# Moving the first and the last list of a listed graph layer, and one pair of gathers

**Profiler page.** How to read it: one execution, slowest core, us unless ns; L and a number is a source line. 1 busy time by engine, 2 the same in 40 slices (tenths; PEclk the granted TensorE clock), 3 DMA queues, 4 the chain that set the end, 5 groups by cost and what they waited for, 6 DMA issues and landing times.

```text
span 227.8 us, 6552 instructions; the slowest of 8 cores (220.2 to 227.8 us)
## 1 busy us (share of the span) xinstructions
PE 190.3 (84%) x2540; PEld 163.3 (72%) x2540; DVE 180.8 (79%) x525; ACT 147.0 (65%) x302; POOL 116.1 (51%) x119
## 2 busy tenths in 40 slices
PE   0976994665998889995899999997979959999960
PEld 0312684554887779995699999997969959999640
DVE  3449790999359889999999999998869986779740
ACT  2378692295894008972587988886868847899210
POOL 8108560087881245488667866578545680222200
PEclk9999999566569999999999999999999988999976
DMA  6999999976999806998899999999999999410010
GB/s 143 284 324 329 324 346 213 403 246 190 290 292 334 328 12 190 320 351 338 218 357 299 323 332 326 323 339 326 315 322 321 341 323 319 166 43 4 0 40 25
DMA packets 8055, 58.78 MB, mean 258 GB/s; under 512 B 1387, under 2 KB 1644, under 8 KB 3485
## 3 DMA queue, kind: packets, MB, share of 16 engines
q0 software_dynamic: 5520, 40.96, 53.9%
q1 hardware_dynamic: 2482, 17.18, 23.9%
q10 hardware_dynamic: 18, 0.18, 0.4%
HBM read 62.01 MB, written 0.33 MB: 274 GB/s over the span
## 4 chain that ended last, share of the span: by engine, by line
PE 50%; DVE 22%; DMA 15%; issue 7%; SPq 2%; ACT 0%; ACTq 0%; DVEq 0%
PE psum L546 25%; DMA ring<-at_own 15%; PE psum L527 12%; DVE junk L969 5%; DVE masked_own L822 5%; PE psum L555 4%; PE psum L430 3%; DVE row_hot L880 2%; PE psum L419 2%; SPq L369 1%; PE psum L407 1%; PE psum L615 1%; DVE stats L805 1%; DVE listed L907 1%; DVE column_hot L872 1%
## 5 line engine op out<-in xcount | busy, mean ns | idle before, releaser
L713 ACT ACTIVATE masked<-psum 125x500 fp8e4<-125x500 f32 x150 | 83.6, 595 | 21.4 <-PE psum L527 17.0
L546 PE MATMUL psum<-first,masked 125*128 125x129 f16 (+1 forms) x1200 | 93.5, 221 | 0.0
L969 DVE SCALAR_TENSOR_TENSOR junk<-raw 125x1250 fp8e4<-125x1250 f32 x60 | 89.2, 1515 | 3.0 <-DMA raw<-adj_rows,half_index 2.9
L546 PEld LDWEIGHTS psum<-first,masked 125*128 125x128 fp8e4 x1200 | 75.0, 98 | 0.5 <-ACT masked L713 0.4
L527 PE MATMUL psum<-moving,raw 128*128 128x125 bf16 x600 | 58.2, 220 | 8.7 <-issue 5.6
L1202 POOL DMA_INDIRECT raw<-adj_rows,half_index x30 | 42.9, 1430 | 21.0 <-PE psum L527 10.6
L527 PEld LDWEIGHTS psum<-moving,raw 128*128 128x128 bf16 x600 | 42.4, 102 | 11.4 <-issue 6.4
L430 PE MATMUL psum<-first,masked_own 125*128 125x128 f16 (+1 forms) x400 | 35.0, 249 | 1.4 <-DVE masked_own L822 0.8
L430 PEld LDWEIGHTS psum<-first,masked_own 125*128 125x128 fp8e4 x400 | 30.3, 114 | 6.7 <-issue 3.9
L419 PE MATMUL psum<-raw 96*128 96x512 bf16 (+1 forms) x80 | 23.5, 393 | 11.9 <-DVE masked_own L822 11.7
L822 DVE SCALAR_TENSOR_TENSOR masked_own<-ring,psum 125x625 fp8e4<-125x625 f32 x25 | 19.5, 805 | 10.6 <-DMA ring<-at_own 5.8
(11 more groups left out here) (146 smaller groups left out, 203.2 us busy)
## 6 DMA issues: line engine op xcount, KB each, us to landing
ring<-at_own SPq DMA_DIRECT2D x5, 1562.5 KB, 22.8
raw<-at_own SPq DMA_DIRECT2D x2, 1562.5 KB, 27.4
x_all<-x_nodes SPq DMA_DIRECT2D x4, 640.0 KB, 19.3
at_keep<-at_own SPq DMA_DIRECT2D x1, 1562.5 KB, 13.0
raw<-y_t SPq DMA_DIRECT2D x1, 625.0 KB, 6.0
raw<-adj_rows,half_index POOLq DMA_INDIRECT x30, 15.6
x<-h_own SPq DMA_DIRECT2D x1, 320.0 KB, 41.6
ring<-y_nodes SPq DMA_DIRECT2D x1, 320.0 KB, 4.6
```

Source lines behind the costliest of these rows:

```text
L546: last = nc.tensor.matmul(sums_of(g)[:, 0:width], masked[0:ROWS, n % MASKED, b * G:b * G + P], first[0:ROWS, j, cols], start=j == 0 and wi ...
L713: nc.scalar.activation(masked[0:ROWS, n % MASKED, 0:GROUP], bank_of("group", n)[0:ROWS, 0:GROUP], ACT.Relu, saturate=False).then_inc(maske ...
L969: nc.vector.scalar_tensor_tensor(out=junk[0:G, k % 2 * PART:(k % 2 + 1) * PART], in0=entries, scalar=1.0, in1=entries, op0=ALU.is_equal, o ...
```

**Starting point.**

- time, median of 3 runs: 230.69 us (229.65 to 231.2)
- time of the profiled execution: 229.59 us
- span of its slowest core (core 4): 227.8 us
- spans of the 8 cores: 220.2 to 227.8 us
- busy: TensorE matmul, VectorE, ScalarE, GpSimd: 84%, 79%, 65%, 51%
- moved by DMA: 58.78 MB, mean 258 GB/s
- chain of waits: TensorE 50%, VectorE 22%, DMA 15%, issue 7%

**Reference program.**

```python
h = jnp.maximum(_layernorm(x, axis=-1), 0.0)
# first layer: adjacency masked by equal labels, rows normalised
adj1 = adj * (y @ y.T)
adj1 = adj1 / jnp.maximum(jnp.sum(jnp.abs(adj1), axis=1, keepdims=True), 1e-12)
x = x + 0.9 * (adj1 @ h) + 0.1 * h0
# second layer
h = jnp.maximum(_layernorm(x, axis=-1), 0.0)
support = jnp.concatenate([h, adj @ h], axis=1)
x = x + jax.nn.relu(support @ weight + bias)
```

**Change tried.** The first list's steps on VectorE stand directly behind mask 14 (before: behind masks 16 and 18), and TensorE packs it ahead of own sum 10; the table SUMS_FIRST is changed for tiles 16 and 17. For the last list, the numbers and places are copied out of PSUM in the new `keep_places` where `hot_part(2)` stood; `hot_part(2)`, `hot_rows(2)` and `finish_list(2)` stand in VectorE's groups 2, 3 and 6, and TensorE packs that list at the start of group 5, into a free part of group 5's sum bank. The second layer's own part waits for `hot_read` and no longer for the last list. GpSimd issues the two raw gathers of group 1 behind strip 7 (before: behind strip 9 and the node gather of group 2).

```diff
+    LAST_LIST_IN = 5
-    SUMS_FIRST = {..., 15: 5, 16: 8, 17: 13, 18: 14}
+    SUMS_FIRST = {..., 15: 5, 16: 6, 17: 12, 18: 14}
+    LIST_AT = 10
+        last_list_ps = bank(4 + LAST_LIST_IN % 2)[:, BANK // 2:BANK // 2 + 3 * LISTED]
...
 tensor, own stage:
                     while sums < until:
+                        if sums == LIST_AT:
+                            list_part(0)
                         sum_own(sums)
                         sums += 1
...
-                    if t == PARTS[0][1] + 3:
-                        list_part(0)
...
 tensor, add_up(n), q == 0:
+                        if g == LAST_LIST_IN:
+                            list_part(len(PARTS) - 1)
...
-                    if g == 2 and q == 1:
-                        list_part(2)
                     if g == 2 and q == 8:
                         pe.wait_ge(own_split, 1)
-                        pe.wait_ge(list_copied, len(PARTS))
+                        pe.wait_ge(hot_read, 1)
...
 vector:
+                def keep_places(k):
+                    lo, hi, _ = PARTS[k]
+                    cols = slice(lo - OWN_TILES, hi - OWN_TILES)
+                    v.wait_ge(needed, k + 1)
+                    v.wait_ge(numbered, k + 1)
+                    v.wait_ge(placed, k + 1)
+                    for i, numbers in enumerate((tile_no, row_no, number_ps)):
+                        nc.vector.tensor_tensor(value[0:ROWS, i, cols], numbers[0:ROWS, cols], need[0:ROWS, cols], ALU.mult)
+                    nc.vector.tensor_copy(pos[0:ROWS, 0:cols.stop], pos_ps[0:ROWS, 0:cols.stop]).then_inc(hot_read, 1)
...
                     if t == PARTS[0][1] - 1:
                         need_part(0)
                         measure(2)
-                    if t == PARTS[0][1] + 1:
                         hot_part(0)
                         hot_rows(0)
                         invert_piece(2)
-                    if t == PARTS[0][1] + 3:
                         finish_list(0)
...
-                hot_part(2)
+                keep_places(2)
                 check(0, 3)
-                check_places(2)
                 for g in range(1, LISTED - 2):
                     check(g, 0)
                     start_tile(g - 1)
                     norm_tile(g - 1)
+                    if g == LAST_LIST_IN + 1:
+                        finish_list(2)
                     if g > 1:
                         invert_tile(g - 2)
                     check(g, 1)
                     add_tile(g - 1)
                     measure_tile(g - 1)
-                    if g == 1:
-                        hot_rows(2)
-                    if g == 2:
-                        finish_list(2)
                     check(g, 2)
+                    if g == LAST_LIST_IN - 3:
+                        hot_part(2)
+                        check_places(2)
                     check(g, 3)
+                    if g == LAST_LIST_IN - 2:
+                        hot_rows(2)
...
 gpsimd:
-                for s in range(EARLY_STRIPS, STRIPS):
+                split_strip(EARLY_STRIPS)
+                for h in range(HALVES):
+                    gather_raw(1, h)
+                for s in range(EARLY_STRIPS + 1, STRIPS):
                     split_strip(s)
                 gather_node(2)
-                for h in range(HALVES):
-                    gather_raw(1, h)
```

More of the change, by code:

```diff
@@ L77, in listed_path @@
     X_AFTER = (0, 1, 3, 3)
-    SUMS_FIRST = {7: 1, 8: 1, 9: 2, 10: 2, 11: 3, 12: 3, 13: 4, 14: 4, 15: 5, 16: 8, 17: 13, 18: 14}
+    SUMS_FIRST = {7: 1, 8: 1, 9: 2, 10: 2, 11: 3, 12: 3, 13: 4, 14: 4, 15: 5, 16: 6, 17: 12, 18: 14}
+    LIST_AT = 10
     CATCH_UP = 35
@@ L145, in listed_path @@
         place = sb("place", [P, 3, REST])
+        pos = sb("pos", [P, REST])
         value = sb("value", [P, 3, REST])
@@ L254, in listed_path @@
         hot_ready = sem("hot_ready")
+        hot_read = sem("hot_read")
         gathered_list = sem("gathered_list")
@@ L454, in list_part @@
                 def list_part(k):
+                    to = last_list_ps if k == len(PARTS) - 1 else list_ps
                     lo, hi, n = PARTS[k]
@@ L459, in list_part @@
                     for t in range(LISTED_FROM[k] - OWN_TILES, hi - OWN_TILES):
-                        last = nc.tensor.matmul(list_ps[0:G, at:at + 3 * n], row_hot[0:ROWS, t, :],
+                        last = nc.tensor.matmul(to[0:G, at:at + 3 * n], row_hot[0:ROWS, t, :],
                                                 column_hot[0:ROWS, t, :, 0:n],
@@ L845, in hot_part @@
                     group = a if k == 0 else b
[L846 to L851, removed]
+                    if k == len(PARTS) - 1:
+                        v.wait_ge(hot_read, 1)
+                        pos_of = pos
+                    else:
+                        pos_of = pos_ps
+                        v.wait_ge(needed, k + 1)
+                        v.wait_ge(numbered, k + 1)
+                        v.wait_ge(placed, k + 1)
+                        for i, numbers in enumerate((tile_no, row_no, number_ps)):
+                            nc.vector.tensor_tensor(value[0:ROWS, i, cols], numbers[0:ROWS, cols], need[0:ROWS, cols], ALU.mult)
+                    link(nc.vector.tensor_scalar(a0, pos_of[0:ROWS, from_cols], -(base + (each - 1) / 2), 1.0 / each, ALU.add, ALU.mult))
                     link(nc.vector.tensor_scalar(a, a0, ROUND, ROUND, ALU.add, ALU.subtract))
-                    link(nc.vector.scalar_tensor_tensor(out=b, in0=a, scalar=-float(each), in1=pos_ps[0:ROWS, from_cols],
+                    link(nc.vector.scalar_tensor_tensor(out=b, in0=a, scalar=-float(each), in1=pos_of[0:ROWS, from_cols],
                                                         op0=ALU.mult, op1=ALU.add))
@@ L858, in hot_part @@
                         nc.vector.scalar_tensor_tensor(out=numbers_of,
-                                                       in0=pos_ps[0:ROWS, from_cols].unsqueeze(1).to_broadcast([ROWS, 3, width]),
+                                                       in0=pos_of[0:ROWS, from_cols].unsqueeze(1).to_broadcast([ROWS, 3, width]),
                                                        scalar=FIRST_PLACE[k + 1] - 0.5, in1=value[0:ROWS, :, from_cols],
@@ L863, in hot_part @@
                         early = slice(0, from_cols.start)
-                        nc.vector.scalar_tensor_tensor(out=place[0:ROWS, 0, early], in0=pos_ps[0:ROWS, early], scalar=base - 0.5,
+                        nc.vector.scalar_tensor_tensor(out=place[0:ROWS, 0, early], in0=pos_of[0:ROWS, early], scalar=base - 0.5,
                                                        in1=need[0:ROWS, early], op0=ALU.is_gt, op1=ALU.mult,
@@ L902, in finish_list @@
                     nc.vector.tensor_copy(entries_of[0:G, 3 * at:3 * (at + n)],
-                                          list_ps[0:G, 3 * at:3 * (at + n)]).then_inc(list_copied, 1)
+                                          (last_list_ps if k == len(PARTS) - 1 else list_ps)[0:G, 3 * at:3 * (at + n)]
+                                          ).then_inc(list_copied, 1)
                     v.wait_ge(list_copied, k + 1)
@@ L1065, in _ @@
                     measure_tile(g - 1)
-                    if g == 1:
+                    check(g, 2)
+                    if g == LAST_LIST_IN - 3:
+                        hot_part(2)
+                        check_places(2)
+                    check(g, 3)
+                    if g == LAST_LIST_IN - 2:
                         hot_rows(2)
-                    if g == 2:
-                        finish_list(2)
-                    check(g, 2)
-                    check(g, 3)
                     if g == LABEL_CHECK_AT:
```

**After the run.** Faster: a run takes 4.0% less time than it did.

The changed kernel takes 221.27 us (median of 4 runs, 220.16 to 224.14), the kernel before 230.47 us in the same comparison. That is 9.2 us less. The ratio is 0.9596, with a 95% interval of 0.9539 to 0.9654: 4.0% faster. The profiled execution has spans of 212.3 to 218.4 us over the cores (before 220.2 to 227.8).

A forecast was written before the change was run, and what follows sets the result against it. The prediction took the kernel, where the change acts first, to wait for data and then for VectorE. Own stage 4, plus last list 1, less saved places 0.4, gave 4.6 us: 230.7 - 4.6 = 226.1 us, range 221.0 to 230.8.

The forecast's parts named there:

- The step that failed: Own stage: 8.3 us of VectorE work leave the way of masks 15 to 19; TensorE's backlog passes on 4 us.
- Some 3 us of the list would not fit into VectorE's 5.30 idle us: VectorE before mask 15: of the first list's 8.3 us, some 3 may not fit and hold mask 15 back a little.
- The last list's move: Groups: the last list leaves VectorE's full stretch, TensorE's 3.02 us wait for group 3's rows shortens; 1 us gained at the end.
- the saved places: Last list: saving the places was forecast to cost some 0.4 us more.
- The earlier gathers: Group 1's raw gathers come earlier, moving bytes into a stretch with DMA share 0.79; no separate gain in the sum.
- The rival: Own stage ends 3 us later, mask 15 waiting and chunks 6 and 7 losing bandwidth: 233.7 us; slower by over 1%: 0.10.

**Why the prediction fell short.**

It forecast 226.1 us, a gain of 4.6 us; measured were 221.27 us, 9.2 us less than the kernel before in the same comparison. The direction and the place were right, the size was half. Mask n below is VectorE's masking of own tile n; mask 39 is the last of the own stage. Starts of masks are means over the 8 cores of one execution, good to about 1 us.

**The main cause of the outcome** is the first list's new place on VectorE, in front of mask 15. With it alone the kernel took 0.9675 (0.9529 to 0.982) of the time before, and the last mask started 7.3 us sooner, of 7.5 us for the whole change. What follows the last mask is as long as before (142.1 beside 142.7 us), so the own stage's gain is the kernel's.

**The step that failed** was this: some 8 us of VectorE leave the way of masks 15 to 19, but TensorE's backlog of own sums at the low clock passes on only 4 us of it to the end of the own stage. The term measured 7.5 us. Mask 19 started 6.4 us sooner, and all of that, with 1.1 us more, was still there at the last mask. With only `hot_part(0)` and `hot_rows(0)` moved, 3.1 us less passed between masks 15 and 19, and 3.0 us less between masks 15 and 39; the time ratio was 0.9828 (0.9756 to 0.99), where half of the saving would have been 0.7%.

I took TensorE's 13 us without a gap behind the list for a limit that stays in its place. But there was no backlog: right in front of them, on core 4, TensorE had stood idle for 2.23 and 2.42 us, waiting for VectorE's masks. With `hot_part(0)` and `hot_rows(0)` moved, the same stretch began 4.1 us sooner (51.03 instead of 55.11 us), though its first matmuls ran at the lower level of the clock as before. I had also read the clock from core 4 alone, whose 0.56 from 55 to 68 us was the lowest of all cores; their mean was 0.73.

The clock comes second. With filler matmuls in TensorE's gaps and the old order, it was 1.00, mask 19 stayed within 0.6 us of its place, and the last mask came 4.1 us sooner; the time ratio was 0.987 (0.9772 to 0.9968). So the low clock of the kernel before did cost time behind mask 19. The change got back part of that: from 40 to 55 us the clock was 0.80 as the mean of the cores, before it was 0.63, and masks 19 to 39 took 30.4 us instead of 31.5 (27.9 with the fillers). My sum held the clock fixed. The Trainium skill, "TensorE: Matmul & The Clock Gate", section "HAM oscillation — how this bites in real kernels", tells of a kernel whose waits throw TensorE back to the half clock, so that it starts each next piece of work cold. The trace before agrees, with 0.50 from 55 to 64 us on core 4, behind the wait of 2.42 us.

**Some 3 us of the list would not fit into VectorE's 5.30 idle us:** they nearly fitted. Mask 15 started at 38.8 us after and 38.7 before. With the first list alone moved it started at 39.3 us, and in the kernels that left the list behind it, at 37.5 to 38.7, so the list may hold it back by up to 1 us. I had carried over 8.3 us for the list, but 4.0 of them were no work. `finish_list(0)` took 5.3 us before and 1.3 us after, as the mean of the cores, as its small steps no longer run beside GpSimd's splits. That was visible ahead of the result: in the trace before, four instructions over four elements a partition took 1.09 to 1.28 us, others like them 0.17. The cause was shown by moving only `invert_piece(2)`, 0.4 us of work that lets those splits run earlier: the list's end shrank to 1.3 us. The time fell by 2.4% (ratio 0.9764, 0.9672 to 0.9855); part of that came behind mask 19, at a higher clock. The Trainium skill, "SBUF — State Buffer", section "Who interferes with whom", says that VectorE and GpSimd share one pair of ports, that a copy or `tensor_scalar` in a two-port mode and one GpSimd instruction exclude each other for a whole instruction, and that an instruction with two inputs in SBUF contends as well. The trace agrees: 1.10 us for a `tensor_scalar` and 1.28 for a `tensor_tensor`, each ending within 0.1 us of GpSimd's, and 0.16 for either when GpSimd was idle.

**The last list's move, 1 us, less 0.4 us for the saved places:** this fits what was measured, which is within the noise. Alone it gave a ratio of 0.9967 (0.9914 to 1.002), 0.8 us with no change included in the interval. In the full change TensorE's wait of 3.0 us for `moving` fell to 0.4 us, and its other waits at the same line rose from 5.6 to 7.3 us on core 4. The 0.4 us came from no row; the one instruction that was added for it, the copy of the places, took 0.18 us.

**The earlier gathers** were given no gain of their own, and alone gave a ratio of 0.9984 (0.9928 to 1.0041).

**The rival, mask 15 held back behind TensorE and chunks 6 and 7 starved (233.7 us):** on core 4 VectorE waited 0.51 us for TensorE before the first list's end, inside its idle time. The DMA share from 40 to 55 us rose from 0.82 to 1.00, and masks 19 to 39, with the last chunks among them, took 1.1 us less than before.

What stays open: how much of the 7.5 us would have been there with the clock held at either level under the new order. No kernel joined the new order with fillers, or with a clock kept low.

**What to carry to other kernels.**

A stretch in which an engine has no gap is no backlog if the engine stood idle right in front of it, waiting for the work that the change moves: then the stretch moves with that work. Its low clock may be a consequence of the same gaps; read it on all cores. Before adding up a block of small instructions, compare the durations of like ones: the same operation at 0.17 and at 1.2 us suggests that the block is waiting for another engine, and a cheap step that moves that other engine may be worth as much as moving the block. What was saved by putting work into VectorE's idle time in front of an arriving chunk was passed on in full here; taking the last list off VectorE's full stretch in the groups gave 0.3%, with no change in the interval.

**What the runs showed of the hardware.**

Four instructions of VectorE over 4 elements a partition took 1.09 to 1.28 us beside GpSimd's `tensor_tensor` over 512, and ended with it. The masks did not stretch: they have one input in SBUF and one in PSUM, and took 0.81 and 0.80 us at 40.23 and 40.96 us after, beside GpSimd's split from 39.52 to 42.00, as they did without one (0.81 us at 39.43 before).

The clock before, on core 4, in stretches of 3 us:

```profile
49.00:52.00 3.00, 0.77 (x8) 0.38 (x6) 3.00 (x10) 2.90 (x3) 2.73 (x3) 0.95 0.43 135
52.00:55.00 3.00, 0.70 (x12) 0.52 (x10) 2.97 (x22) 1.49 (x3) 2.27 (x3) 0.62 0.52 158
55.00:58.00 3.00, 2.89 (x25) 2.61 (x26) 1.80 (x8) 1.85 (x5) 1.13 (x2) 0.50 0.97 293
58.00:61.00 3.00, 3.00 (x25) 2.44 (x24) 1.23 (x3) 1.89 (x6) 2.92 (x3) 0.50 0.93 272
61.00:64.00 3.00, 3.00 (x28) 2.72 (x27) 1.21 (x4) 3.00 (x4) 2.92 (x3) 0.50 1.04 313
```

It was near its upper level (0.95) while TensorE was hardly busy, fell behind those idle stretches to the level of 1.2 GHz, and stayed there while TensorE was busy for all of 58 to 64 us, with 25 to 28 matmuls in 3 us; from 67 to 70 it was 1.00 with 44 matmuls. The other cores had means from 0.71 to 0.82 from 55 to 68 us in the same execution, where core 4 had 0.56, so a clock that is read from one core is not that of the kernel.
